# One wide tile's hidden product kept in PSUM, with one low part of 768 columns

## The chip, the cores and the metric

The kernel runs on one NeuronCore of a Trainium2 chip. The metric is the device time of one execution in microseconds (us). TensorE (PE in the profile, PEld for its weight loads) multiplies and writes PSUM, VectorE (DVE) and ScalarE (ACT) work element by element, GpSimd (POOL) issues the indirect transfers and SyncE (SP) the plain ones.

## The reference

Sixteen graphs of 512 nodes with 128 features go through a graph diffusion layer (eight Euler steps) and then through a mixture of experts, each with a layer norm before it and a residual sum behind it. The change lies in the experts:

```python
logits = flat @ router_w.T
probs = jax.nn.softmax(logits, axis=-1)
topk_probs, topk_idx = jax.lax.top_k(probs, 2)
...
h1 = jnp.einsum('nc,ehc->neh', flat, w1)
h3 = jnp.einsum('nc,ehc->neh', flat, w3)
h = jax.nn.silu(h1) * h3
y = jnp.einsum('neh,ech->nec', h, w2)
out = jnp.einsum('ne,nec->nc', gates, y)
```

There are 8 experts with 341 hidden units each, 8192 tokens, and two experts for every token.

## The kernel before

The first half of the program computes the diffusion layer for pairs of graphs and sorts every token's row twice into `slots`, by expert. The second half goes over 72 tiles (`NTILES`, numbered 0 to 71) of 256 slots, all of one expert each. The 341 hidden units are padded to three chunks of 128 (`HC`), so a tile's hidden layer is 128 partitions by 3 x 256 = 768 columns for `w1`, and as many for `w3`.

All matrix products take fp16 operands as a high and a low part (high times high, high times low, low times high), so a front has 18 matmuls of 256 columns and a back has 18 of 128 columns. For one tile:

- **front**, TensorE, lines 1624 to 1643: `h1` and `h3` into three PSUM banks. In a bank the first 256 columns are `h1`, the second 256 are `h3`. Even tiles use banks 0 to 2, odd tiles banks 5 to 7 (`banks(u)`). Bank 4 takes the backs.
- **silu**, ScalarE, line 768: silu of the first halves into `sil` in SBUF.
- **product**, VectorE, line 1342: second halves times `sil`, into `hf` in SBUF, fp32. It signals `h_whole`.
- **high part**, ScalarE, line 772 (profiled under the helper's line 586): `hf` to fp16 in `Hh`. It signals `h_hi`.
- **low part**, VectorE, line 1346: `hf` minus the high part, to fp16, as three instructions of 256 columns. The last one signals `h_parts`.
- **back**, TensorE, lines 1645 to 1657 (matmuls under the helper's lines 1390 to 1392): `Hh` times `w2` into bank 4.
- **scaling**, ScalarE, line 782: both halves of the result times the gate. GpSimd then scatters them to `ybuf` (line 563).

Tiles 0 to 15 are *narrow*: each step works chunk by chunk with semaphores of its own. Tiles 16 to 71 are *wide*, as in the list above, and the change lies in these alone. A loop of 8 unrolled tiles (`tiles_loop`) orders them: at step t every engine does its share of front(t + 2), then of back(t); ScalarE does the high part of tile t + 2 last. So TensorE's order is front(t + 2), back(t), front(t + 3), back(t + 1), front(t + 4). A front two tiles later takes the same banks again. Before it writes, front(t) waits for the rows of its tile (`xt`) and for `h_whole` of tile t - 2. Back(t) waits for `h_parts` of tile t and for the scaling of tile t - 1 (`y_ready`).

From tile 68 on, and behind the last tile, ScalarE and VectorE also add up finished rows of `ybuf` (`sums`, lines 789 and 1357) in PSUM bank 3.

Of the kernel before, what the change touches and what calls it, by code (L numbers as in the profile page):

```python
# [31 lines left out]
ALU = mybir.AluOpType  # L32
# [19 lines left out]
HC = 3  # L52
SLOT = 256
# [32 lines left out]
SW = 6  # L86
# [3 lines left out]
def p2(n):  # L90
    return float(2.0 ** n)
# [61 lines left out]
def gnn_moe_kernel(nc, x, adj, adj_t, alpha, w_t, d, fc_w, fc_b, router_t, w1_t, w3_t, w2_t, c32, c16, pad, out):  # L153
    with ExitStack() as ctx:
# [3 lines left out]
        def sem(name):  # L158
            return ctx.enter_context(nc.semaphore(name))
# [115 lines left out]
        def carve(words16, dt, pattern, **k):  # L275
            a = Bw[:, at[0]:at[0] + words16]
            at[0] += words16
            if dt != F16:
                a = a.bitcast(dt)
            return a.rearrange(pattern, **k)  # L280
# [4 lines left out]
        sil = stage[:, 0:2 * HC * SLOT].rearrange("p (r c s) -> p r c s", r=2, c=HC)  # L285
        hf = stage[:, 2 * HC * SLOT:4 * HC * SLOT].rearrange("p (r c s) -> p r c s", r=2, c=HC)
        Hh = carve(2 * 2 * HC * SLOT, F16, "p (r h c s) -> p r h c s", r=2, h=2, c=HC)
# [19 lines left out]
        def s(name):  # L307
            if name not in S:
                S[name] = sem(name)
            return S[name]  # L310
# [20 lines left out]
        def landed(t, u):  # L331

            return 16 * (t // UNROLL + 1) if isinstance(t, int) else 16 // UNROLL * (t - u) + 16
# [36 lines left out]
        def narrow(t):  # L370

            return isinstance(t, int) and t < WIDE

        def banks(u):

            return ps[:, 5 * (u % 2):5 * (u % 2) + HC]

        def wide_count(t):

            return t - (WIDE - 1)  # L380
# [204 lines left out]
        def _(act):  # L585
            copy = lambda o, i, sc=1.0: nc.scalar.activation(o, i, ACT.Copy, scale=sc)  # L586
# [20 lines left out]
            for k in range(NC):  # L607
                ins = nc.scalar.activation(An[:, 0, k], adjN[:, k, :], ACT.Identity, scale=sigc[:, k:k + 1])
# [147 lines left out]
            def silu(t, u):  # L756
                q = u % 2
                if narrow(t):
                    for c in range(HC):
                        act.wait_ge(s(f"h_done{c}"), t + 1)  # L760
                        nc.scalar.activation(sil[:, q, c], ps[:, c, 0:SLOT], ACT.Silu,
                                             scale=p2(-SW)).then_inc(s(f"sil{c}"), 1)
                    for c in range(HC):
                        act.wait_ge(s(f"h_whole{c}"), t + 1)
                        copy(Hh[:, q, 0, c], hf[:, q, c]).then_inc(s(f"h_hi{c}"), 1)
                else:
                    act.wait_ge(s(f"h_done{HC - 1}"), t + 1)
                    nc.scalar.activation(sil[:, q], banks(u)[:, :, 0:SLOT], ACT.Silu, scale=p2(-SW)).then_inc(s("sil"), 1)  # L768

            def hidden_hi(t, u):  # L770
                act.wait_ge(s("h_whole"), wide_count(t))
                copy(Hh[:, u % 2, 0], hf[:, u % 2]).then_inc(s("h_hi"), 1)

            def y_out(t, u):
                e = act.snap(expert[u], min_val=0, max_val=E - 1)
# [13 lines left out]
            def sums(n):  # L789
# [3 lines left out]
                copy(ps[:, 3, :].rearrange("p (i d) -> p i d", d=D), half(n)[:, :, 0, :]).then_inc(s("y_first"), 1)  # L793

            tiles_loop(act, expert_of, silu, y_out, between, hidden_hi, sums)
            for n in range(NTILES - FIRST_SUM, sums_old):
                sums(n)
# [3 lines left out]
        def _(dve):  # L801
            v = nc.vector
# [53 lines left out]
            for k in range(NC):  # L856
                blk = adjT[:, k, k * P:(k + 1) * P]
                ins = v.tensor_tensor(blk, blk, ident32, ALU.subtract)
# [8 lines left out]
            for k in range(NC):  # L867
                blk = adjN[:, k, k * P:(k + 1) * P]
                ins = v.tensor_tensor(blk, blk, ident32, ALU.subtract)
# [5 lines left out]
            for k in range(NC):  # L875
                ins = v.scalar_tensor_tensor(An[:, 1, k], adjN[:, k, :], sigc[:, k:k + 1], An[:, 0, k], ALU.mult, ALU.subtract)
# [19 lines left out]
            for p in range(9):  # L896
                i, r = divmod(8 - p, 3)
                ins = v.tensor_scalar(Gf[:, r, 2 - i], ps[:, 1 + p // 3, (p % 3) * D:(p % 3 + 1) * D],
                                      comb(STEPS, p) * p2(SZ - SV[r]), None, ALU.mult)
# [3 lines left out]
            for p in range(STEPS):  # L903
                for j in range(STEPS - p):
                    i, r = divmod(j, 3)
                    ins = v.scalar_tensor_tensor(Gf[:, r, 2 - i], Wp[:, p], DT * comb(p + j, j) * p2(SZ - SV[r]),  # L906
                                                 Gf[:, r, 2 - i], ALU.mult, ALU.add)
# [413 lines left out]
            def hidden(t, u):  # L1321

                q = u % 2

                def whole(c):
                    dve.wait_ge(s(f"sil{c}"), t + 1)
                    v.scalar_tensor_tensor(hf[:, q, c], ps[:, c, SLOT:2 * SLOT], p2(-SW), sil[:, q, c],  # L1327
                                           ALU.mult, ALU.mult).then_inc(s(f"h_whole{c}"), 1)

                def lo(c):  # L1330
                    dve.wait_ge(s(f"h_hi{c}"), t + 1)
                    return v.tensor_tensor(Hh[:, q, 1, c], hf[:, q, c], Hh[:, q, 0, c], ALU.subtract)  # L1332

                if narrow(t):
                    for c in range(HC):
                        whole(c)
                    for c in range(HC - 1):
                        lo(c)
                    lo(HC - 1).then_inc(s("h_parts"), 1)
                else:  # L1340
                    dve.wait_ge(s("sil"), wide_count(t))
                    v.scalar_tensor_tensor(hf[:, q], banks(u)[:, :, SLOT:2 * SLOT], p2(-SW), sil[:, q],  # L1342
                                           ALU.mult, ALU.mult).then_inc(s("h_whole"), 1)
                    dve.wait_ge(s("h_hi"), wide_count(t))
                    for c in range(HC):
                        ins = v.tensor_tensor(Hh[:, q, 1, c], hf[:, q, c], Hh[:, q, 0, c], ALU.subtract)  # L1346
                    ins.then_inc(s("h_parts"), 1)

            gates(NG - 2)
            place(NG - 2)  # L1350
            hidden(0, 0)
            u_all(NG - 1)

# [15 lines left out]
            def combine(n):  # L1369
                dve.wait_ge(s("paired"), n + 1)  # L1370
                v.tensor_tensor(x_rows_of(n), x_rows_of(n), half(n)[:, :, 0, :], ALU.add).then_inc(s("combined"), 1)

            tiles_loop(dve, lambda t, u: None, hidden, lambda t, u: None, between, lambda t, u: None, sums)
            for n in range(NTILES - FIRST_SUM, sums_old):
                sums(n)
# [9 lines left out]
        def _(pe):  # L1385
# [22 lines left out]
            for j in range(9):  # L1408
                ins = mm(ps[:, 7, 256 + j:257 + j], Wp[:, 8 - j], bcol[:], start=True, stop=True)
# [214 lines left out]
            def front(t, u):  # L1624

                e = pe.snap(expert[u], min_val=0, max_val=E - 1)
                pe.wait_ge(s(f"xt{u}"), landed(t, u))
                if not narrow(t):
                    if isinstance(t, int) and t == WIDE + 1:
                        pe.wait_ge(s("table"), 3)  # L1630
                    elif not (isinstance(t, int) and t < WIDE + 2):
                        pe.wait_ge(s("h_whole"), wide_count(t - 2))
                for c in range(HC):
                    if isinstance(t, int) and 0 < t <= WIDE:
                        pe.wait_ge(s(f"h_whole{c}"), t)
                    for n, W in enumerate((W1, W3)):
                        wp = lambda h: W[:, h, bass.ds(e, 1), c * P:(c + 1) * P].rearrange("p a h -> p (a h)")
                        o = (ps[:, c] if narrow(t) else banks(u)[:, c])[:, n * SLOT:(n + 1) * SLOT]
                        hi, lo = wp(0), wp(1)
                        mm(o, hi, XTf[:, u, 0], start=True, stop=False)  # L1640
                        mm(o, hi, XTf[:, u, 1], start=False, stop=False)  # L1641
                        ins = mm(o, lo, XTf[:, u, 0], start=False, stop=True)  # L1642
                    ins.then_inc(s(f"h_done{c}"), 1)
# [16 lines left out]
            early(0, 0)  # L1660
            early(1, 1)
            front(0, 0)
            prefix(NG - 2)
            s2(NG - 1, False)
            tiles_loop(pe, early, front, back, between)


# [32 lines left out]
```

## Time and profile before

| | before |
|---|---|
| median of 3 runs | 646.38 us (644.43 to 646.75) |
| profiled execution | 646.1 us |
| its span in the trace | 644.3 us |
| mean granted TensorE clock | 0.95 of full speed |
| TensorE matmul busy | 556.6 us (86% of the span) |
| VectorE busy | 424.3 us (66%) |
| ScalarE busy | 353.0 us (55%) |
| GpSimd busy | 321.8 us (50%) |

Busy times are shares of the whole span; stages with different limits lie in it. The wide tiles run from about 415 to 610 us. The ends of matmuls are modelled, and matmuls overlap, so the start of one to the start of the next is what tells their pace. What an engine waits for is inferred from semaphore events; "issue" is a wait for nothing that the profile shows.

### The profile page before, as it was taken

How to read it: one execution, taken by the hardware profiler on the slowest of the kernel's cores; microseconds unless marked ns; L12 is line 12 of the kernel's file. 1: busy time of each engine (PE TensorE's matmuls, PEld its weight loads, DVE VectorE, ACT ScalarE, POOL GpSimd, SP SyncE). 2: the span in 40 equal slices, each digit the busy share in tenths (PEclk: the TensorE clock that was granted, in tenths of full speed). 3: DMA queues.
4: the chain of work that ended last, by engine and by line, in shares of the span. 5: the costliest groups of instructions: out<-in, count | busy, mean ns of one | idle time of the engine just before them, and what ended most of it. 6: DMA issues, size and time to landing. Idle time of an engine off the chain costs nothing.

```text
span 644.3 us, 15714 instructions
## 1 busy us (share of the span) xinstructions
PE 556.6 (86%) x5061; PEld 411.9 (64%) x5062; DVE 424.3 (66%) x1390; ACT 353.0 (55%) x762; POOL 321.8 (50%) x360
## 2 busy tenths in 40 slices
PE   3989998997999999999979897789998799999700
PEld 1545574664767576666647786678887688888600
DVE  3976366676868677777648568846666366666664
ACT  2434247565463746465335687657676376777620
POOL 2100013273574757474742877647777466666600
PEclk9999999998999999999979989989999799999855
DMA  6452000310010111011114333423435443435688
GB/s 202 132 185 88 2 1 14 148 33 27 28 36 27 36 36 32 28 36 32 36 44 64 83 79 78 91 52 92 94 85 136 91 94 85 88 83 156 236 257 260
DMA packets 88117, 54.85 MB, mean 85 GB/s; under 512 B 63925, under 2 KB 80821, under 8 KB 86634
## 3 DMA queue, kind: packets, MB, share of 16 engines
q1 hardware_dynamic: 79418, 35.79, 22.4%
q0 software_dynamic: 8640, 18.30, 8.8%
q8 instruction: 34, 0.56, 0.4%
q14 instruction: 25, 0.20, 0.1%
HBM read 22.27 MB, written 24.58 MB: 73 GB/s over the span
## 4 chain that ended last, share of the span: by engine, by line
PE 59%; DVE 16%; POOL 8%; ACT 6%; issue 5%; DMA 3%; SPq 2%; DVEq 0%; ACTq 0%; POOLq 0%
PE ps L1390 13%; PE ps L1391 13%; PE ps L1392 13%; PE ps L1640 7%; PE ps L1642 6%; PE ps L1641 6%; POOL slots L507 4%; POOL rstd L528 2%; DVE stage L1327 1%; DMA B<-ybuf 1%; ACT xn L645 1%; DVE B L1332 1%; DVE gb L906 1%; DMA stage<-in_adj_t 1%; POOL rstd L496 1%
## 5 line engine op out<-in xcount | busy, mean ns | idle before, releaser
L563 POOL DMA_INDIRECT ybuf<-xu,B x142 | 141.7, 998 | 76.8 <-ACT xu L782 47.3
L507 POOL DMA_INDIRECT slots<-pay,idx x128 | 130.2, 1017 | 94.0 <-DVE idx L1088 59.9
L1640 PE MATMUL ps<-B,W 128*128 128x256 f16 x426 | 118.2, 278 | 22.4 <-DVE stage L1327 10.2
L1642 PE MATMUL ps<-B,W 128*128 128x256 f16 x426 | 118.0, 277 | 0.0
L1641 PE MATMUL ps<-B,W 128*128 128x256 f16 x426 | 117.8, 277 | 0.0
L1346 DVE TENSOR_TENSOR B<-stage,B 128x256 f16<-128x256 f32 x165 | 60.5, 422 | 51.4 <-ACT B L586 49.6
L1390 PE MATMUL ps<-W,B 128*128 x426 | 79.0, 224 | 2.0 <-ACT xu L782 2.0
L1391 PE MATMUL ps<-W,B 128*128 x426 | 78.7, 224 | 0.0
L1392 PE MATMUL ps<-W,B 128*128 x426 | 78.6, 223 | 0.0
L586 ACT ACTIVATE B<-stage 128x768 f16<-128x768 f32 (+2 forms) x104 | 65.4, 656 | 15.7 <-DVE stage L1327 10.7
L496 POOL TENSOR_TENSOR rstd<-var,mhalf 128x4 f32<-128x4 f32 x16 | 20.0, 1253 | 102.2 <-DVE var L821 102.0
L1342 DVE SCALAR_TENSOR_TENSOR stage<-ps,stage 128x768 f32<-128x768 f32 x55 | 52.7, 958 | 25.3 <-ACT stage L768 24.1
L768 ACT ACTIVATE stage<-ps 128x768 f32<-128x768 f32 x55 | 44.6, 811 | 40.7 <-PE ps L1642 39.6
L1640 PEld LDWEIGHTS ps<-B,W 128*128 x426 | 42.1, 99 | 37.0 <-issue 30.0
L586 ACT ACTIVATE zb<-ps 128x128 f16<-128x128 f32 (+1 forms) x128 | 28.3, 274 | 51.9 <-PE ps L1392 51.3
L782 ACT ACTIVATE xu<-ps,B 128x128 f32<-128x128 f32 x142 | 44.4, 363 | 21.5 <-PE ps L1392 20.5
L1390 PE MATMUL ps<-B,Xh 128*128 128x512 f16 x128 | 48.5, 379 | 2.9 <-DVE B L891 2.9
L971 DVE SCALAR_TENSOR_TENSOR X<-ps,X 128x128 f32<-128x128 f32 x64 | 18.5, 289 | 47.3 <-ACT zb L586 47.3
L1391 PE MATMUL ps<-B,Xh 128*128 128x512 f16 x128 | 48.5, 379 | 0.0
L1392 PE MATMUL ps<-B,Xh 128*128 128x512 f16 x128 | 48.5, 379 | 0.0
L1642 PEld LDWEIGHTS ps<-B,W 128*128 x426 | 42.2, 99 | 5.6
L1641 PEld LDWEIGHTS ps<-B,W 128*128 x426 | 42.3, 99 | 4.5
(245 smaller groups left out, 1403.7 us busy)
## 6 DMA issues: line engine op xcount, KB each, us to landing
X<-in_x SPq DMA_DIRECT2D x8, 512.0 KB, 4.1
out_rows<-X SPq DMA_DIRECT2D x8, 512.0 KB, 4.9
stage<-in_w_t SPq DMA_DIRECT2D x2, 1364.0 KB
ybuf<-xu,B POOLq DMA_INDIRECT x142
slots<-pay,idx POOLq DMA_INDIRECT x128, 2.4
gb<-ybuf SPq DMA_DIRECT2D x2, 1024.0 KB, 5.0
ub<-ybuf SPq DMA_DIRECT2D x2, 1024.0 KB, 7.5
zb<-ybuf SPq DMA_DIRECT2D x2, 1024.0 KB, 9.0
```

The costliest lines, as they stand in the source:

```text
L507: nc.gpsimd.indirect_dma_start(out=slots, out_offset=bass.IndirectOffsetOnAxis(ap=places[:, k, tt:tt + 1], axis=0), in_=rows[:, tt, :], in ...
L563: nc.gpsimd.indirect_dma_start(out=ybuf, out_offset=bass.IndirectOffsetOnAxis(ap=XS[:, u, a, 0:1], axis=0), in_=Y[:, u % NY, a, :], in_off ...
L586: copy = lambda o, i, sc=1.0: nc.scalar.activation(o, i, ACT.Copy, scale=sc)
L768: nc.scalar.activation(sil[:, q], banks(u)[:, :, 0:SLOT], ACT.Silu, scale=p2(-SW)).then_inc(s("sil"), 1)
L1342: v.scalar_tensor_tensor(hf[:, q], banks(u)[:, :, SLOT:2 * SLOT], p2(-SW), sil[:, q], ALU.mult, ALU.mult).then_inc(s("h_whole"), 1)
L1346: ins = v.tensor_tensor(Hh[:, q, 1, c], hf[:, q, c], Hh[:, q, 0, c], ALU.subtract)
L1390: mm(out_ap, lhs(0), rhs(0), start=first, stop=False)
L1391: mm(out_ap, lhs(0), rhs(1), start=False, stop=False)
L1392: return mm(out_ap, lhs(1), rhs(0), start=False, stop=last)
L1640: mm(o, hi, XTf[:, u, 0], start=True, stop=False)
L1641: mm(o, hi, XTf[:, u, 1], start=False, stop=False)
L1642: ins = mm(o, lo, XTf[:, u, 0], start=False, stop=True)
```

## The change

The product of a wide tile is written back over the second halves of its PSUM banks, and the high and low parts are taken from there. The low part is one instruction of 768 columns instead of three of 256. `hf` is used by narrow tiles only. Since the banks now hold the product until the low part has been taken, a front waits for `h_parts` of the tile two before it, no longer for `h_whole`.

```diff
@@ banks
+        def product(u):
+
+            return banks(u)[:, :, SLOT:2 * SLOT]
@@ ScalarE, hidden_hi
                 act.wait_ge(s("h_whole"), wide_count(t))
-                copy(Hh[:, u % 2, 0], hf[:, u % 2]).then_inc(s("h_hi"), 1)
+                copy(Hh[:, u % 2, 0], product(u)).then_inc(s("h_hi"), 1)
@@ VectorE, hidden, wide tiles
                     dve.wait_ge(s("sil"), wide_count(t))
-                    v.scalar_tensor_tensor(hf[:, q], banks(u)[:, :, SLOT:2 * SLOT], p2(-SW), sil[:, q],
+                    v.scalar_tensor_tensor(product(u), product(u), p2(-SW), sil[:, q],
                                            ALU.mult, ALU.mult).then_inc(s("h_whole"), 1)
                     dve.wait_ge(s("h_hi"), wide_count(t))
-                    for c in range(HC):
-                        ins = v.tensor_tensor(Hh[:, q, 1, c], hf[:, q, c], Hh[:, q, 0, c], ALU.subtract)
-                    ins.then_inc(s("h_parts"), 1)
+                    v.tensor_tensor(Hh[:, q, 1], product(u), Hh[:, q, 0], ALU.subtract).then_inc(s("h_parts"), 1)
@@ TensorE, front
                     elif not (isinstance(t, int) and t < WIDE + 2):
-                        pe.wait_ge(s("h_whole"), wide_count(t - 2))
+                        pe.wait_ge(s("h_parts"), t - 1)
```

VectorE's instructions of tiles 16 and 17 and the last table copy between them stand like this before (`stage` is the memory of `sil` and `hf`, `B` that of `Hh`, `ps` is PSUM):

```order
L1332 TENSOR_TENSOR B<-stage,B 128x256 [waits h_hi2]
L1342 SCALAR_TENSOR_TENSOR stage<-ps,stage 128x768 [waits sil]
L1346 TENSOR_TENSOR B<-stage,B 128x256 [waits h_hi]
L1346 TENSOR_TENSOR B<-stage,B 128x256 x2
L1275 CAST stage<-ps 1x2x23 [waits tab_psum]
```

and like this with the change:

```order
L1336 TENSOR_TENSOR B<-stage,B 128x256 [waits h_hi2]
L1346 SCALAR_TENSOR_TENSOR ps<-ps,stage 128x3x256 [waits sil]
L1349 TENSOR_TENSOR B<-ps,B 128x768 [waits h_hi]
L1279 CAST stage<-ps 1x2x23 [waits tab_psum]
L1346 SCALAR_TENSOR_TENSOR ps<-ps,stage 128x3x256 [waits sil]
```

Nothing changes places; two instructions of a tile are gone. On TensorE, in the loop, the end of a back and the beginning of the next front stand like this before (line 1603 loads the number of the tile's expert into a register):

```order
L1392 MATMUL ps<-W,B 128x128
L1603 ISA
L1603 TENSOR_LOAD stage
L1626 ISA
L1632 REGISTER_ALU [waits xt0]
L1640 ISA [waits h_whole]
L1640 MATMUL ps<-B,W 128x256
```

and like this with the change:

```order
L1394 MATMUL ps<-W,B 128x128
L1605 ISA
L1605 TENSOR_LOAD stage
L1628 ISA
L1634 REGISTER_ALU [waits xt0]
L1642 ISA [waits h_parts]
L1642 MATMUL ps<-B,W 128x256
```

The order on TensorE is the same; the wait in front of a front's first matmul is for the other semaphore, and the back behind that front is queued behind it.

## Rows read from the trace of the kernel before

**Rows 1.** Windows: us; busy us (instructions) of PE, PEld, DVE, ACT, POOL; clock, DMA.
```profile
508.00:603.00 95.00, 93.56 (x1074) 82.64 (x1072) 60.58 (x119) 67.47 (x120) 59.06 (x60) 1.00 0.49 124
432.00:496.00 64.00, 62.57 (x721) 55.16 (x719) 41.43 (x81) 45.29 (x81) 49.37 (x51) 1.00 0.43 98
```

**Rows 2.** Waits, 460 to 600 us: in total, times, longest.
```profile
DVE B L1346 <- ACT B L586: 37.1, 40, 1.5
...
ACT stage L768 <- PE ps L1642: 28.1, 40, 8.5
...
PE ps L1640 <- issue: 1.2, 4, 0.4
```

**Rows 3.** Timeline of a wide tile: start us, us, what [idle before <-releaser].
```profile
520.83 0.28 PE L1640 MATMUL ps<-B,W 128*128 128x256 f16 x1
...
523.01 0.81 ACT L768 ACTIVATE stage<-ps 128x768 f32<-128x768 f32 x1 [0.47 <-PE ps L1642]
...
523.85 0.96 DVE L1342 SCALAR_TENSOR_TENSOR stage<-ps,stage 128x768 f32<-128x768 f32 x1 [0.18 <-ACT stage L768]
...
524.11 0.63 ACT L782 ACTIVATE xu<-ps,B 128x128 f32<-128x128 f32 x2 [0.30 <-PE ps L1392]
...
524.84 0.84 ACT L586 ACTIVATE B<-stage 128x768 f16<-128x768 f32 x1
...
525.72 1.09 DVE L1346 TENSOR_TENSOR B<-stage,B 128x256 f16<-128x256 f32 x3 [0.91 <-ACT B L586]
...
526.90 0.22 PE L1392 MATMUL ps<-W,B 128*128 x1
...
527.12 0.28 PE L1640 MATMUL ps<-B,W 128*128 128x256 f16 x1
```

**Rows 4.** Chain of waits: start us, us, what; VectorE releases a front.
```profile
421.13 0.12 DVE stage L1275
421.25 0.23 issue
421.49 0.28 PE ps L1640
```

**Rows 5.** Lines by form, VectorE: busy us, mean ns, idle before.
```profile
L1346 DVE TENSOR_TENSOR B<-stage,B 128x256 f16<-128x256 f32 x165 | 60.5, 422 | 51.4 <-ACT B L586 49.6 <-issue 1.8
L1342 DVE SCALAR_TENSOR_TENSOR stage<-ps,stage 128x768 f32<-128x768 f32 x55 | 52.7, 958 | 25.3 <-ACT stage L768 24.1
...
L1005 DVE TENSOR_TENSOR pay<-xn,pay 128x512 f16<-128x512 f32 x16 | 11.2, 699 | 7.2 <-ACT pay L586 6.9
...
L1362 DVE TENSOR_TENSOR X<-ps,X 128x512 f32<-128x512 f32 x12 | 8.3, 692 | 0.4
...
L1360 DVE TENSOR_TENSOR ps<-ps,ub 128x512 f32<-128x512 f32 x4 | 2.8, 700 | 2.9 <-ACT ps L586 2.9
```

**Rows 6.** Lines by form, ScalarE: copies from SBUF and from PSUM.
```profile
L586 ACT ACTIVATE B<-stage 128x768 f16<-128x768 f32 x55 | 46.4, 843 | 4.2
...
L586 ACT ACTIVATE Vw<-ps 128x512 f16<-128x512 f32 x32 | 18.9, 590 | 30.7 <-PE ps L1392 30.7
...
L586 ACT ACTIVATE Xh<-xu 128x512 f16<-128x512 f32 x16 | 10.1, 629 | 0.4
```

**Rows 7.** Timeline, tile 18's low part and the front of tile 20.
```profile
431.04 1.09 DVE L1346 TENSOR_TENSOR B<-stage,B 128x256 f16<-128x256 f32 x3 [0.91 <-ACT B L586]
...
432.16 0.28 PE L1640 MATMUL ps<-B,W 128*128 128x256 f16 x1
```

**Rows 8.** Chain of waits behind the last front.
```profile
606.67 0.37 ACT xu L782
...
607.27 0.29 PE ps L1390
...
609.79 0.33 ACT xu L782
```

**Rows 9.** Timeline, the front behind the one long stop.
```profile
502.55 0.39 PE L1640 MATMUL ps<-B,W 128*128 128x256 f16 x1 [6.12 <-DMA B<-slots]
...
508.21 0.27 PE L1640 MATMUL ps<-B,W 128*128 128x256 f16 x1
```

## The prediction

> **What bounds the kernel now.** I read the windows over the wide tiles first, because everything that changes lies there. In 508 to 603 us TensorE is busy for 93.56 of 95 us and in 432 to 496 us for 62.57 of 64, at a granted clock of 1.00; VectorE stands at 60.58 and ScalarE at 67.47 of the 95 [rows 1]. So two engines have about 30% to spare and the third has nothing. The waits say the same from the other side: ScalarE waits for TensorE's last front matmul (28.1 us in 40 times), VectorE waits for ScalarE (37.1 us in 40 times), and TensorE waits for neither; its only repeated entry is 1.2 us of "issue" [rows 2]. Idle time on VectorE is thus what TensorE leaves it, and work taken from VectorE is worth nothing by itself. What can count is the order of events between engines, since the change also gives TensorE a later event to wait for.
>
> For that I read one tile in the timeline [rows 3]. Its front starts at 520.83. The silu runs from 523.01 to 523.82, the product from 523.85 to 524.81, the scaling of an older tile on ScalarE from 524.11 to 524.74, the high part from 524.84 to 525.68, the low part in three pieces from 525.72 to 526.81. TensorE meanwhile does the back, the next front and the next back, whose last matmul starts at 526.90, and the front after next begins at 527.12. Two tiles take 527.12 - 520.83 = 6.29 us, 3.14 us each. Before the change that front needs the product, which was there at 524.81, 2.3 us early. With the change it needs the low part, which ends 0.31 us before it.
>
> **What a signal from VectorE costs TensorE.** The chain has one clean case at full view: a VectorE instruction on line 1275 ends at 421.25 and the front that waits for it begins at 421.49, after 0.23 us of "issue" [rows 4]. So a low part must end at least 0.23 us ahead of a front. The present 0.31 would just do; what matters is how the chain silu, product, high part, low part changes in length.
>
> **The change part by part.**
>
> *Product, now written to PSUM.* Before: 958 ns for 768 columns, from PSUM and SBUF to SBUF. Nothing in the trace does it with an output in PSUM at this width. The nearest rows have 512 columns: PSUM plus SBUF to PSUM takes 700 ns, PSUM plus SBUF to SBUF 692 [rows 5]. That is +8 ns, and I take 0.97 us. The lower bound is no difference, 0.958. For the upper one I charge the three banks as three separate instructions at what the low part's pieces need in a row, 1.09 us [rows 3], though the present product already reads three banks in one.
>
> *High part, now read from PSUM.* Before: 843 ns from SBUF. At 512 columns a ScalarE copy to fp16 takes 629 ns from SBUF and 590 from PSUM [rows 6], 39 ns less. I take 843 - 39 = 804 ns; bounds: 804 and the unchanged 843.
>
> *Low part, one instruction that reads PSUM.* Before: 1.09 us for the three [rows 3]. The product is one two-operand instruction of 768 columns and takes 958 ns; at 512 columns one takes 692 ns with a PSUM operand and 699 ns from SBUF alone, with fp16 output [rows 5], so a PSUM operand shows as no cost. I take 0.96 us, 0.13 less than now; bounds: 0.95, and the unchanged 1.09.
>
> By the Trainium skill, "VectorE: DVE Perf Modes", section "The TRN2 errata — SBUF-src ops pay a fixed extra latency per instruction", a VectorE instruction with a PSUM source has 62 cycles more of fixed cost than one from SBUF, at 0.96 GHz some 65 ns. This speaks against the change, as the low part would gain only 0.07 us by an estimate from that page, and the spare time below would be 0.17 us; the sum would still be within 0.1 us of mine. The trace has 692 ns against 699 and sides with no difference.
>
> *The chain together.* 0.01 longer in the product, 0.04 shorter in the high part, 0.13 shorter in the low part: 0.16 us shorter. In the tile of the timeline the scaling, which is ahead of the high part on ScalarE, ends at 524.74 and is not in the way. The low part then ends at 526.65 instead of 526.81; plus 0.23 it frees the front for 526.88, and the front is due at 527.12. There are 0.24 us to spare, so nothing is lost here and, as TensorE sets the pace, nothing gained.
>
> *Where it is tighter.* Fronts 18 to 71 get the new wait, 54 of them. I compared the end of the low part with the front that will need it for all of them. The present distance is at least 0.15 us for all but one; 0.16 us of shortening make it 0.31 or more, above 0.23. The one is front 20: the low part of tile 18 runs 431.04 to 432.13, the front starts at 432.16 [rows 7]. The distance of 0.03 grows to 0.19, so this front loses 0.04 us. Front 17 waits for the last table as before, and the front behind the one long stop waits for a transfer till 502.55 [rows 9], long after its low part.
>
> *Queued behind the wait.* On TensorE every back stands behind a front. If a front waits longer, the back of the tile two earlier, its scaling, and GpSimd's scatters come later by as much; VectorE and ScalarE then wait too. With 0.04 us once, this is nothing. The back's own wait for `h_parts` comes after that of the front and is satisfied by it.
>
> *The tail.* Behind the last front a back waits for ScalarE's scaling, not for the low part: the scaling begins at 606.67 and the back at 607.27 and the last scaling at 609.79 [rows 8]. A low part that ends 0.16 us sooner moves none of these. Worth 0.
>
> *The sum.* 646.1 us of the profiled execution + 0.04 - 0 = 646.1; its span of 644.3 and the 1.8 us around it stay as they are. The three runs have a median of 646.38, 0.3 above it. I forecast 646.2 us.
>
> **The rivals.**
>
> *A. The front's new wait becomes the last event (slower).* Place: line 1642 of the changed kernel, in front of the first matmul of each front. In a steady state the chain then sets two tiles: front, silu, product, high part, low part, signal, front. It decides from the point where this chain is 0.24 us longer than my sum of it. Take the upper bounds of all three instructions: the product 0.12 above my value, the high part 0.04, the low part 0.13, together 0.29, an excess of 0.05 us per pair of tiles; 27 pairs give 1.4 us, 647.5. To be slower by over 0.5% (3.2 us of 646) it takes 0.12 us per pair, so a chain 0.36 us longer than my sum. Were the product as dear as three pieces from scratch (3 x 0.42 = 1.26 [rows 5]), the excess would be 0.05 + 0.17 = 0.22, times 27 is 5.9 us: 652.0. For it: the distance is thin, a wait that is already satisfied hides much, and the wait is repeated 54 times. Against: the 700 to 692 ns pair, and that a delay is shared by two tiles.
>
> *B. The chain, not TensorE, sets the pace (faster).* Then 0.16 us are gained in each pair: 27 x 0.16 = 4.3 us, 641.8. For it: the back's last matmul at 526.90 is followed by the front 0.22 us later [rows 3], so there is a small pause between them that something causes. Against: the trace puts TensorE's idle time down to "issue", never to VectorE or ScalarE [rows 2], and a chain with 0.31 us left over before the front did not cause it.
>
> *C. The wide low part saves nothing.* If it takes 1.09 us, only 0.03 us of the chain are won, the usual front still has 0.11 to spare, front 20 loses 0.17 and a few fronts near the distance of 0.15 lose 0.05. That gives about 646.4 and is no change for a measurement. The change would then not do what it says, but the time doesn't tell.
>
> *D. The clock falls (slower).* After the stop of 6.12 us a front and a back took from 502.55 to 508.21, 5.66 us where 3.14 are usual [rows 9]: 2.5 us for one such fall. Short new pauses could bring one or two, 649 to 651. Against: both steady windows hold 1.00 with the short pauses between back and front that they have [rows 1].
>
> **How the numbers follow.** A difference under 0.5% is about what a measurement of this kernel can't tell from none. My forecast has 0.70, C 0.11, A 0.10 (0.01 of it in the mild form that stays within 0.5%), B 0.05, D 0.04. Same is 0.70 + 0.11 + 0.01 = 0.82, faster 0.05, slower 0.09 + 0.04 = 0.13. The likeliest case alone has 645.0 to 647.3, by the scatter of the runs shown and the bounds of the costs. The range of 644.2 to 649.8 takes that scatter on the low side and A's milder half and one fall of the clock on the high side.
>
> **What would show it.** In the changed profile: the product near 0.97 us, the high part near 0.80, the low part as one instruction near 0.96; VectorE's busy time down by some 55 x 0.3 us (the three pieces overlap, and are counted at 0.42 each); TensorE as busy in the steady windows, with fronts 3.14 us apart and no wait for VectorE in them except for front 20. The forecast is wrong if TensorE's front shows repeated waits for line 1349, if the product costs more than 1.1 us, or if fronts come closer together than 3.1 us.

## The result and the profile after

| | before | changed |
|---|---|---|
| median | 645.68 us (644.43 to 646.75, 7 runs) | 641.70 us (641.38 to 643.71, 7 runs) |
| profiled execution's span | 644.3 us | 640.8 us |
| mean granted TensorE clock | 0.95 | 0.95 |
| TensorE matmul busy | 556.6 us | 558.8 us |
| VectorE busy | 424.3 us | 416.6 us |
| ScalarE busy | 353.0 us | 351.1 us |
| GpSimd busy | 321.8 us | 317.3 us |

The ratio is 0.9945 with a 95% interval of 0.993 to 0.996: the change makes the kernel faster by 0.55%. I had given that 0.05; the forecast of 646.2 us and the range from 644.2 up were wrong. (There are 71 tiles, numbered 0 to 70, one fewer than the section on the kernel says; 53 fronts, those of tiles 18 to 70, get the new wait.)

The three instructions that the change touches came out nearly as forecast. These are their groups after, with busy us and mean ns, to be read against [rows 5] and [rows 6]:

```profile
L1346 DVE SCALAR_TENSOR_TENSOR ps<-ps,stage 128x768 f32<-128x768 f32 x55 | 53.2, 967 | 30.4 <-ACT stage L772 30.2 <-issue 0.2
L1349 DVE TENSOR_TENSOR B<-ps,B 128x768 f16<-128x768 f32 x55 | 52.7, 958 | 49.7 <-ACT B L590 46.2 <-issue 3.5
...
L590 ACT ACTIVATE B<-ps 128x768 f16<-128x768 f32 x55 | 44.6, 811 | 4.3
```

The product takes 967 ns (I had 0.97 us), the low part 958 (0.96), the high part 811 (804). VectorE's busy time fell by 7.7 us. The waits of the changed kernel in 460 to 600 us (in total, times, longest) read like [rows 2]: VectorE waits for ScalarE, TensorE for neither of them. Its one real wait is for a transfer:

```profile
DVE B L1349 <- ACT B L590: 35.8, 40, 1.6
...
PE ps L1642 <- DMA B<-slots: 3.9, 1, 3.9
...
PE ps L1642 <- issue: 1.0, 3, 0.4
```

So where are the 3.5 us between the two spans? The starts of fronts in both traces tell (first front matmul of each, us):

| front of tile | before | changed | changed minus before |
|---|---|---|---|
| 17 | 421.49 | 422.16 | +0.67 |
| 39 | 493.30 | 493.67 | +0.37 |
| 40 | 502.55 | 500.73 | -1.82 |
| 42 | 511.35 | 508.49 | -2.86 |
| 70 | 600.60 | 597.60 | -3.00 |
| end | 644.3 | 640.8 | -3.5 |

The 0.67 us up to front 17 are scatter between executions: the twelve kernels of this document differ ahead of front 16 in nothing but some early pad rows, and it starts between 410.70 and 413.57 us in their traces, in these two at 411.38 and 412.22. From front 17 on, 22 tiles up to front 39 bring 0.30 us and 28 tiles behind front 42 bring 0.14. Between front 39 and front 42 stand 3.23 us. That is the one long stop of TensorE [rows 9]: tile 40's rows come late. The stop is shorter by 2.19 us (9.25 us from front to front, now 7.06), and the slow front with its back behind it takes 4.49 instead of 5.66.

Who is late there? SyncE loads the tiles. Ahead of tile 40 it also issues eight transfers of pad rows (line 437, now 441), and ahead of each tile's second load it waits until the scatters of an older tile have landed (line 423, now 427). The timeline of SyncE in the kernel before:

```profile
482.19 0.39 SPq L424 DMA_DIRECT2D B<-slots  x1
483.31 1.23 SPq L421 DMA_TRANSPOSE B<-slots  x1
...
488.58 9.65 SPq L437 DMA_DIRECT2D slots<-in_pad  x8
499.00 1.25 SPq L421 DMA_TRANSPOSE B<-slots  x1
```

and in the changed one:

```profile
480.98 0.39 SPq L428 DMA_DIRECT2D B<-slots  x1
482.10 1.23 SPq L425 DMA_TRANSPOSE B<-slots  x1
...
487.38 9.65 SPq L441 DMA_DIRECT2D slots<-in_pad  x8
497.80 1.26 SPq L425 DMA_TRANSPOSE B<-slots  x1
```

SyncE's last wait ahead of the pad rows is for scatters of tile 29 to land, in front of the loads at 482.19 and 480.98. These are its waits in 478 to 482.5 us, before and after (in total, times, longest); in 483 to 488 us it has none in either trace:

```profile
SPq L424 <- DMA ybuf<-xu,B: 2.8, 1, 2.8
...
SPq L428 <- DMA ybuf<-xu,B: 2.7, 1, 2.7
```

Although TensorE is 0.37 us behind, SyncE is 1.20 us ahead, since GpSimd's scatters came sooner: the second one of tile 29 starts at 479.72 before and at 478.36 with the change. GpSimd has no rest in this stretch: it also scatters the last group's token rows (line 507), back to back with 0.30 us of issue between two. Its last longer pause ends at 430.51 before and at 431.19 with the change, and the 39 instructions from there to that scatter take 49.21 and 47.17 us. The scatters among them last 2.13 us more than 0.957 us each before, and 0.09 with the change: that is the whole difference. So GpSimd's instructions became shorter. Before, VectorE and GpSimd in the timeline:

```profile
459.55 0.95 POOL L563 DMA_INDIRECT ybuf<-xu,B  x1 [0.30 <-issue]
...
460.04 1.10 DVE L1346 TENSOR_TENSOR B<-stage,B 128x256 f16<-128x256 f32 x3 [0.91 <-ACT B L586]
...
460.81 1.16 POOL L563 DMA_INDIRECT ybuf<-xu,B  x1 [0.30 <-issue]
...
463.16 1.09 DVE L1346 TENSOR_TENSOR B<-stage,B 128x256 f16<-128x256 f32 x3 [0.91 <-ACT B L586]
...
463.53 1.21 POOL L563 DMA_INDIRECT ybuf<-xu,B  x1 [0.30 <-issue]
```

A scatter takes 0.96 us, but up to 1.21 us when it starts while the low part runs on VectorE. I compared all 126 scatters between 418 and 615 us with what ran on VectorE at the time: before, 45 took over 0.975 us and all 45 met line 1346; none of the 18 that met only line 1342 did (product: one operand in PSUM, one in SBUF). In the changed kernel 2 of 126 did. The group of the scatters to `ybuf`, before and in the changed kernel:

```profile
L563 POOL DMA_INDIRECT ybuf<-xu,B x142 | 141.7, 998 | 76.8 <-ACT xu L782 47.3 <-issue 29.6
...
L567 POOL DMA_INDIRECT ybuf<-xu,B x142 | 136.5, 962 | 79.0 <-ACT xu L786 49.7 <-issue 29.3
```

That gave theory G: the low part with two SBUF operands holds up GpSimd's scatters; without that, GpSimd is earlier, SyncE with it, and the long stop is shorter. Rival L: the shorter low part itself is what brings the time.

### The profile page after: what moved, and what is told of

Read it like the earlier page. It is cut to its first block, busy times and chain, and to the rows that moved or that the text cites. A ratio compares the mean times of both kernels' runs of the same rounds, so it can differ in the third digit from the quotient of the medians.

```text
span 640.8 us, 15604 instructions
## 1 busy us (share of the span) xinstructions
PE 558.8 (87%) x5061; PEld 413.1 (64%) x5062; DVE 416.6 (65%) x1280; ACT 351.1 (55%) x762; POOL 317.3 (50%) x360
## 4 chain that ended last, share of the span: by engine, by line
PE 60%; DVE 15%; POOL 8%; ACT 5%; issue 5%; DMA 4%; SPq 2%; ACTq 0%; DVEq 0%; POOLq 0%
PE ps L1392 13%; PE ps L1393 13%; PE ps L1394 13%; PE ps L1642 7%; PE ps L1644 6%; PE ps L1643 6%; POOL slots L511 4%; POOL rstd L532 2%; DMA B<-ybuf 1%; ACT xn L649 1%; DVE stage L1331 1%; DVE gb L910 1%; DMA stage<-in_adj_t 1%; DVE B L1336 1%; POOL rstd L500 1%
## 5 line engine op out<-in xcount | busy, mean ns | idle before, releaser
L567 POOL DMA_INDIRECT ybuf<-xu,B x142 | 136.5, 962 | 79.0 <-ACT xu L786 49.7
L1349 DVE TENSOR_TENSOR B<-ps,B 128x768 f16<-128x768 f32 x55 | 52.7, 958 | 49.7 <-ACT B L590 46.2
L1346 DVE SCALAR_TENSOR_TENSOR ps<-ps,stage 128x768 f32<-128x768 f32 x55 | 53.2, 967 | 30.4 <-ACT stage L772 30.2
L590 ACT ACTIVATE B<-ps 128x768 f16<-128x768 f32 (+1 forms) x63 | 49.4, 783 | 17.0 <-PE ps L1394 12.8
L975 DVE SCALAR_TENSOR_TENSOR X<-ps,X 128x128 f32<-128x128 f32 x64 | 18.5, 289 | 47.1 <-ACT zb L590 47.1
```

The lines of the kernel that those rows point to most:

```text
L567: nc.gpsimd.indirect_dma_start(out=ybuf, out_offset=bass.IndirectOffsetOnAxis(ap=XS[:, u, a, 0:1], axis=0), in_=Y[:, u % NY, a, :], in_off ...
L1346: v.scalar_tensor_tensor(product(u), product(u), p2(-SW), sil[:, q], ALU.mult, ALU.mult).then_inc(s("h_whole"), 1)
L1349: v.tensor_tensor(Hh[:, q, 1], product(u), Hh[:, q, 0], ALU.subtract).then_inc(s("h_parts"), 1)
```

## The experiments

Runs of one group were timed on the same chip, with the kernel before beside them (medians 645.57, 646.17 and 646.41 us for the three groups). "Excess" is the time above 0.957 us, summed over the 130 GpSimd scatters from front 16 on in the profiled execution; "stop" is the distance of the fronts 39 and 40, 3.14 us where nothing is late.

| kernel | median us | ratio to before (95%) | excess us | stop us |
|---|---|---|---|---|
| before | 645.68 | 1 | 5.8 | 9.25 |
| changed | 641.70 | 0.9945 (0.993 to 0.996) | 0.4 | 7.06 |
| e1, three pieces from PSUM | 641.88 | 0.9948 (0.9925 to 0.997) | 0.4 | 7.11 |
| e2, one instruction from SBUF | 652.71 | 1.0108 (1.0078 to 1.0139) | 17.5 | 12.99 |
| e3, extra work, two SBUF operands | 644.17 | 0.9973 (0.9959 to 0.9987) | 4.4 | 7.91 |
| e4, extra work, one in PSUM | 642.32 | 0.9946 (0.9926 to 0.9966) | 0.4 | 7.00 |
| e5, only the wait | 646.49 | 1.0006 (0.9991 to 1.002) | 6.2 | 9.40 |
| e6, before, pad rows at 30 to 37 | 640.54 | 0.9916 (0.9891 to 0.9941) | 5.7 | 3.1 |
| e7, changed, pad rows at 30 to 37 | 638.25 | 0.9886 (0.9867 to 0.9905) | 0.4 | 3.1 |
| e8, changed, pad rows at 22 to 29 | 637.35 | 0.9862 (0.9843 to 0.9881) | 0.4 | 3.2 |
| e9, before, pad rows at 22 to 29 | 636.74 | 0.9859 (0.984 to 0.9879) | 5.2 | 3.2 |
| e10, e2 with pad rows at 22 to 29 | 641.57 | 0.9923 (0.9905 to 0.9941) | 27.5 | 3.0 |

**e1: the low part in three pieces again, from PSUM.**

```diff
-                    v.tensor_tensor(Hh[:, q, 1], product(u), Hh[:, q, 0], ALU.subtract).then_inc(s("h_parts"), 1)
+                    for c in range(HC):
+                        ins = v.tensor_tensor(Hh[:, q, 1, c], product(u)[:, c], Hh[:, q, 0, c], ALU.subtract)
+                    ins.then_inc(s("h_parts"), 1)
```

> The change, but the low part again in three instructions of 256 columns, each from PSUM. Theory G (GpSimd: its scatters of wide tiles are stretched from 0.96 to up to 1.21 us only while the low part with two SBUF operands runs on VectorE; without that, the tile loads behind them and the pad rows are issued earlier and TensorE's one long stop is shorter): the operand in PSUM is what counts, so scatters stay at 0.96 us and the time stays at that of the change, 641 to 643 us. Rival L (the low part being shorter, as one instruction, is what brings the gain): the low part takes 1.09 us again and the time goes back towards 645.

It keeps the whole gain, 641.88 us, though VectorE is busy for 424.1 us again, as before. With its operand in PSUM it does not matter how many instructions the low part is made of; L is out. ScalarE's shorter high part is in e1 too, so this run alone does not exclude it; e3 does, which keeps it and loses most of the gain.

**e2: the kernel before, the low part as one instruction from SBUF.**

```diff
-                    for c in range(HC):
-                        ins = v.tensor_tensor(Hh[:, q, 1, c], hf[:, q, c], Hh[:, q, 0, c], ALU.subtract)
-                    ins.then_inc(s("h_parts"), 1)
+                    v.tensor_tensor(Hh[:, q, 1], hf[:, q], Hh[:, q, 0], ALU.subtract).then_inc(s("h_parts"), 1)
```

> The kernel before, with the low part as one instruction of 768 columns from hf in SBUF; product and high part as before. Theory G: still two SBUF operands, so scatters are stretched as before (some 5 us in all over the wide tiles, perhaps a little less, since the instruction is 0.13 us shorter) and the time stays at 645 to 646.5. Rival L: most of the gain appears, 642 to 643.

Both expectations missed: it is 7 us slower than before, although VectorE does less. The low part did get shorter, to 0.96 us. But the timeline shows what one long instruction does to GpSimd that three short ones do not:

```profile
466.16 0.96 DVE L1345 TENSOR_TENSOR B<-stage,B 128x768 f16<-128x768 f32 x1 [0.91 <-ACT B L586]
...
466.43 1.52 POOL L563 DMA_INDIRECT ybuf<-xu,B  x1 [0.30 <-issue]
...
469.27 0.96 DVE L1345 TENSOR_TENSOR B<-stage,B 128x768 f16<-128x768 f32 x1 [0.91 <-ACT B L586]
...
469.52 1.54 POOL L507 DMA_INDIRECT slots<-pay,idx  x1 [0.30 <-issue]
```

A scatter that starts 0.27 us into it takes 1.52 us, 0.56 more than 0.96; between three pieces the delay is 0.25 at most. The chain of waits of this kernel runs from GpSimd through the landing to SyncE, and the stop is 13 us long, 3.7 more than before. Tiles 38 and 39 are late too, with 5.77 and 3.88 us between the fronts from 37 to 39:

```profile
485.52 1.52 POOL ybuf L563
487.04 0.30 issue
487.35 0.96 POOL ybuf L563
...
488.61 3.10 DMA ybuf<-xu,B
491.88 0.39 SPq L424
```

By L, merging the pieces is the useful half of the change. Alone it is the harmful one.

**e3 and e4: the changed kernel with extra, unused work on VectorE.** 384 columns between product and low part, where VectorE waits for ScalarE, for tiles 16 to 65; both operands in SBUF, or one in PSUM bank 3. e3:

```diff
+                    flat = lambda a: a[:, q].rearrange("p c s -> p (c s)")
+                    if not (isinstance(t, int) and t >= FIRST_SUM - 2):
+                        v.tensor_tensor(flat(hf)[:, 0:3 * D], flat(sil)[:, 0:3 * D], flat(sil)[:, 3 * D:6 * D], ALU.add)
```

and e4 reads `ps[:, 3, 0:3 * D]` in place of the first operand.

> The change, plus one unused VectorE addition of 384 columns per wide tile (tiles 16 to 65) between product and low part, with both operands in SBUF; VectorE waits for ScalarE there anyway. Theory G: scatters that meet it are stretched again, 2 to 5 us in all, and the time goes up to 643.5 to 646. Rival L: nothing changes, 641.7.

> As the run before, but one operand of the unused addition lies in PSUM bank 3. Theory G: no scatter is stretched and the time stays at 641.5 to 643. If it goes up as much as with both operands in SBUF, the length of VectorE's work and not its operands is the cause.

The extra instruction takes 0.55 us in both. With both operands in SBUF the excess is 4.4 us and the median 644.17, 2.5 above the change and 1.9 above e4 on the same chip; with one in PSUM the excess is 0.4 and the ratio to the kernel before is that of the change, 0.9946. So it is the place of the operands and not VectorE's load that counts. GpSimd's 39 instructions up to the second scatter of tile 29 say the same: they take 47.16 us in e1, 47.17 in e4, 47.96 in e3 and 55.16 in e2, which is 47.1 us plus the excess of the scatters among them (0.09, 0.09, 0.88 and 8.05 us).

**e5: the kernel before with the front's new wait alone.**

```diff
-                        pe.wait_ge(s("h_whole"), wide_count(t - 2))
+                        pe.wait_ge(s("h_parts"), t - 1)
```

> The kernel before, with only the wait of a front moved from h_whole to h_parts. My sum had 0.31 us between the end of the low part and the front, above the 0.23 a signal takes, and three fronts below it: no change, 645.5 to 646.5. If the front's wait mattered (rival A of the prediction), it would be slower by over 1 us.

1.0006: the wait costs nothing that can be measured, even with the low part at 1.09 us. (In the kernel before, five low parts and not three end less than 0.23 us ahead of their front: those that fronts 19, 20, 31, 69 and 70 need.) This part of the prediction held.

**e6 to e9: the pad rows spread over eight tiles, so that the long stop is gone.** The loop over `E` on lines 433 to 437 is taken out; instead:

```diff
             def load_tiles(first, end):
                 for t in range(first, end):
+                    if PAD_FROM <= t < PAD_FROM + E:
+                        pad_row(t - PAD_FROM)
```

where `pad_row(e)` loads the row number and issues the one transfer, the first of them behind the same two waits as before. `PAD_FROM` is 30 in e6 (kernel before) and e7 (changed).

> The kernel before, with the eight pad rows' transfers issued one each ahead of the loads of tiles 30 to 37 instead of all eight ahead of the load of tile 40. Theory G: TensorE's long stop (6.12 us and a front at half clock behind it) shrinks to under 2 us or goes; 636 to 642 us. If SyncE is late by as much at tile 38, it is only moved: 645.

> The change, with the pad rows issued the same way. Theory G: the stretched scatters cost time only through the long stop, so with the stop gone this is within 1 us of the kernel before with the same edit, where the change itself brings 3.6 us. Rival L (gain from shorter VectorE work in every tile): the distance of 3.6 us stays.

The stop is gone and both are faster, but 2.3 us stayed between the two medians where I had expected under 1 (their spans in the profiled executions are 637.7 and 636.7). The six runs of e6 spread from 637.26 to 641.75, and those of e7 lie within that, so this rest is little above the noise. In both traces one late tile is left, with 3.9 us between fronts 36 and 37, so TensorE still waited for SyncE somewhere. With `PAD_FROM` at 22 that could go too.

> The change, with the pad rows issued one each ahead of the loads of tiles 22 to 29. The run with tiles 30 to 37 left one gap of 3.9 us between the fronts 36 and 37. In the stretch of tiles 22 to 29 SyncE waits for GpSimd's scatters anyway, up to 6 us at a time, so that gap should go as well: 637 to 638 us.

> The kernel before with the same edit. If stretched scatters cost time only where TensorE has to stop for a tile, this is within 1 us of the run with the change and the same edit. If 2 us or more are left between them, the change gives something in the tiles themselves that the long stop doesn't explain.

Now TensorE waits for no transfer from 430 us on in either, and the two are the same: 637.35 us with the change, 636.74 without it, at ratios of 0.9862 and 0.9859. From front 17 to front 70 it is 170.22 us with the change and 170.41 without, where the two given kernels have 175.44 and 179.11. The scatters are stretched in the kernel before nearly as much as ever. This is their group in e9, the kernel before with early pad rows:

```profile
L568 POOL DMA_INDIRECT ybuf<-xu,B x142 | 141.3, 995 | 68.6 <-ACT xu L787 36.9 <-issue 31.7
```

and this in e8, with the change:

```profile
L572 POOL DMA_INDIRECT ybuf<-xu,B x142 | 136.9, 964 | 73.1 <-ACT xu L791 42.0 <-issue 31.1
```

5 us less of GpSimd's time are worth nothing once TensorE does not wait for what hangs on it. As far as four runs of each can tell, all of the change's gain came through late tiles, the stop above all. Both beat the two given kernels, by 4 us and more, and either may be kept; the edit is one of SyncE's order alone.

**e10: e2 with the early pad rows.**

> The low part as one instruction from SBUF, which was 7 us slower than before with scatters stretched by 17 us in all, now with the pad rows issued one each ahead of tiles 22 to 29. Theory G: much of the 7 us came through TensorE's long stop, so 638 to 643 us. If the cost came from VectorE's or ScalarE's chain, the distance of 7 us to the kernel before with the same edit stays.

641.57 us, as G said, but 4.8 us above e9. GpSimd's excess of 27.5 us is now enough to make tiles late by itself: 5.65 us between fronts 37 and 38 and 4.63 between 38 and 39, in the stretch where GpSimd has no rest. Delay of GpSimd is free up to a point, and this is past it.

## Why the prediction was wrong

*What bounds the kernel.* TensorE sets the pace of the wide tiles, as I wrote, and still does. The failing step is what I made of it: that, VectorE having time to spare, only the order of events between engines can count, so that the low part entered the sum with its duration alone ("a PSUM operand shows as no cost") and the span of 644.3 us stayed as it is. That VectorE's time itself is worth nothing is borne out by e1 and e4. But I looked for what waits for VectorE through semaphores, found nobody, and stopped. The low part acts on GpSimd without any semaphore: taking one of its operands from PSUM brought GpSimd's excess from 5.8 us to 0.4, SyncE 1.20 us ahead, the stop from 9.25 us to 7.06, and with the front behind it 3.23 of the 3.5 us between the spans.

*The three durations* were right to 7 ns. The sign "VectorE's busy time down by some 55 x 0.3 us" was misread: the 60.5 us of busy time in [rows 5] are the union of the three pieces, 1.1 us for each tile, so 7.7 us came off and not 16.5. The sign "closer together than 3.1 us" could not tell anything, as both traces have fronts 2.99 us apart. *The signal*: the changed kernel has the same clean case, 0.24 us from VectorE to a front. *Front 20* has a distance of 0.19 us between low part and front, as worked out, and still comes 3.03 us after front 19 as before, so not even the 0.04 were lost. *Rival A* is refuted by e5 and by the three durations, *rival C* by the low part's 958 ns.

*Rival B* named a time of 641.8 us, next to the measured 641.7. That is chance: it had the chain of VectorE and ScalarE set the pace, to be paid back in 27 pairs of tiles, and the table of fronts shows 0.44 us in all steady tiles together.

*The stop* was in my rows [rows 9] with its cause, a transfer, and I used it only to say that the front behind it loses nothing. I did not ask what that transfer waited for. Its chain leads to the scatters and the pad rows. A term "stop, 6.12 us, ends with what GpSimd does" belonged in the sum. In the groups of the profile before, the scatters of line 563 take 998 ns on average, while an undisturbed one takes 0.96; this difference of 0.04 times 142 is 5 to 6 us of GpSimd's time. What it is worth could not be had from the trace without following the chain.

*Rival D*, a falling clock, had a real cost and the wrong sign: no new fall came, and the one behind the stop got cheaper, by 1.17 us of the 2.5 that I had for it. In 496 to 513 us the granted clock is 0.80 before and 0.90 after (columns: busy us of PE, PEld, DVE, ACT, POOL; clock; DMA). Before:

```profile
496.00:513.00 17.00, 10.88 (x96) 9.05 (x94) 5.07 (x9) 6.14 (x12) 8.79 (x10) 0.80 0.46 102
```

and changed:

```profile
496.00:513.00 17.00, 13.08 (x136) 11.45 (x134) 7.12 (x8) 8.35 (x16) 8.76 (x10) 0.90 0.46 104
```

By these shares 6.8 of the 17 us were at the lower of the two levels (1.2 GHz) before, and 3.4 after the shorter stop. The front and back behind the stop are 1.17 us shorter, of the 3.23 us.

*What stays open.* Tile 40's load itself took 3.32 us before and 2.71 after; no run tells why, and it is 0.6 of the 2.2 us of the stop. The 2.3 us between e6 and e7, against 1.0 in their profiled spans and 0.54 from front 17 to front 70, are not explained either. The 0.5 us behind the last front need no cause in the change: all twelve traces lie between 43.09 and 43.69 us there, the kernel before at the upper end and e2, without the change, at the lower.

## What to carry to other kernels

Before work taken off an idle engine is priced at nothing, look at what shares something with it other than a semaphore: put its instructions beside GpSimd's scatters in the timeline and see whether the same instruction has two durations. A long stop of the bounding engine is worth following to its first cause before any small term is summed: here 5 us of GpSimd's time counted for up to 4 us as long as a tile was late by them, and for nothing once none was (e8 and e9). And an edit of two halves should be run as halves: here moving the product to PSUM is worth 3.7 us (e1), merging the instructions is worth nothing beside it, and without it costs 7 us (e2).

## What the runs showed of the hardware

An indirect scatter on GpSimd takes 0.96 us alone or beside a VectorE instruction with one operand in PSUM. Beside one with both operands in SBUF it took up to 1.21 us where VectorE's instructions had 256 columns (0.42 us), up to 1.29 at 384 columns (0.55 us), and up to 1.74 at 768 columns (0.96 us). It is held until the instruction ends: in the traces of the kernel before, e2 and e3, 127 scatters between 418 and 615 us started while such an instruction was running and were stretched, and all but one ended 0.83 to 0.86 us behind the end of that instruction. One that begins later than the scatter hardly touched it (0.98 us at most). So a run of short instructions lets a scatter in sooner than one long one.

The delay can fall on VectorE as well. Where such an instruction and a scatter started within 0.05 us of each other, the scatter took 0.96 to 0.98 us and VectorE's instruction was up to 0.08 us longer: 4 of the 165 low-part pieces before took 0.47 to 0.50 us instead of 0.42, and the extra addition of e3 once 0.63 instead of 0.55. From PSUM none did: the low part of the changed kernel took 956 to 960 ns in all 55 tiles.

The Trainium skill has the rule in "SBUF — State Buffer", section "Who interferes with whom": a VectorE instruction with two SBUF inputs contends with a GpSimd instruction that reads SBUF, and one with at most one such input does not. The runs agree, with 0.4 us of excess against 4.4 to 27.5. The same section infers that a `tensor_tensor` does not hold up the descriptors of GpSimd's transfers; here the `tensor_tensor` of 768 columns stretched their issue from 0.96 to 1.74 us, and the measurement decides. Whether it is the descriptors that are held up or the reading of the scatter's row numbers, which lie in SBUF, no run here shows.
